# A two-layer decoder: the order of the two halves between the first cross-attention and the first expert layer

### What does this kernel compute?

```python
x = x + _L0_attn_ref(_layernorm(x), ...)
x = x + _L0_xattn_ref(_layernorm(x), ctx_768, ...)
x = x + _L0_ffn_ref(_layernorm(x), ...)
...

def _L0_xattn_ref(image_features, text_features, Wq, bq, Wk, bk, Wv, bv):
    query = jnp.einsum('bqi,ih->bqh', image_features, Wq) + bq
    key = jnp.einsum('bkt,th->bkh', text_features, Wk) + bk
    value = jnp.einsum('bkt,th->bkh', text_features, Wv) + bv
    scores = jnp.einsum('bqh,bkh->bqk', query, key) * scale
    weights = jax.nn.softmax(scores, axis=-1)
    return jnp.einsum('bqk,bkh->bqh', weights, value)

def _L0_ffn_ref(x, gate_w, w1, b1, w2, b2, w3, b3, sw1, ...):
    scores = jax.nn.softmax((xt @ gate_w.T), axis=-1)
    top_vals, top_idx = lax.top_k(scores, TOP_K)          # 2 of 8
    combine = jnp.sum(one_hot(top_idx, N_EXPERTS) * top_vals[..., None], axis=1)
    for each expert:                                      # dense, all tokens
        h = jax.nn.silu(xt @ W1 + B1) * (xt @ W3 + B3)
        acc = acc + c[:, None] * (h @ W2 + B2)
    z = jax.nn.silu(xt @ sw1 + sb1) * (xt @ sw3 + sb3) @ sw2 + sb2
    return acc + z
```

### What does the change do?

The call lists of the four engines are reordered; no function, shape or instruction changes. On GpSimd half 0's root of norm 2 goes before half 1's root of norm 1. On VectorE half 0's residual add, moments, norm and the gate's subtraction each go before half 1's counterparts. On TensorE half 0's transposes go before half 1's; then half 0's first third product and its gate stand before half 1's queries, and half 0's first product stands before half 1's scores. ScalarE swaps the two copies to `XT` and the two exponentials.

```diff
--- before.py
+++ after.py
@@ -537,8 +537,8 @@
                 nc.gpsimd.tensor_tensor(e, e, per_row(sm[:, t, 2, :], S), ALU.mult).then_inc(c_prob, 1)
 
             root(1, 0)
+            root(2, 0)
             root(1, 1)
-            root(2, 0)
             root(2, 1)
             add_part(0, 0, 0)
             add_part(0, 0, 1)
@@ -1190,13 +1190,13 @@
             keys_values1(5)
             keys_values1(6)
             keys_values1(7)
+            transpose_xn(2, 0, 7)
             transpose_xn(1, 1, 6)
-            transpose_xn(2, 0, 7)
+            up0_third(0, 0)
+            gate(0)
             cross0_q(1)
-            up0_third(0, 0)
+            up0_first(0, 0)
             cross0_scores(1)
-            gate(0)
-            up0_first(0, 0)
             up0_third(0, 1)
             cross0_transpose(1)
             cross0_values(1)
@@ -1661,11 +1661,11 @@
             keys_values1(5)
             keys_values1(6)
             keys_values1(7)
+            copy_xt(2, 0, 7)
             copy_xt(1, 1, 6)
-            copy_xt(2, 0, 7)
             cross0_q(1)
+            gate_exp(0)
             cross0_exp(1)
-            gate_exp(0)
             cross0_copy(1)
             silu(0, 0)
             silu(0, 1)
@@ -2204,13 +2204,13 @@
             cross0_prob(0)
             sums_inverse(1)
             add_attention(1)
-            ln_moments(1, 1)
             cross0_add(0)
             ln_moments(2, 0)
+            ln_moments(1, 1)
+            ln_apply(2, 0)
             ln_apply(1, 1)
-            ln_apply(2, 0)
+            gate_sub(0)
             cross0_sub(1)
-            gate_sub(0)
             cross0_prob(1)
             gate_sum(0)
             gate_first(0)
```

### What did one profiled run look like?

How to read it: one execution, slowest core, us unless ns; L and a number is a source line. 1 busy time by engine, 2 the same in 40 slices (tenths; PEclk the granted TensorE clock), 3 DMA queues, 4 the chain that set the end, 5 groups by cost and what they waited for, 6 DMA issues and landing times.

```text
span 251.2 us, 5580 instructions
## 1 busy us (share of the span) xinstructions
PE 235.4 (94%) x2036; PEld 158.7 (63%) x2041; DVE 172.5 (69%) x574; ACT 142.2 (57%) x297; POOL 79.1 (32%) x137
## 2 busy tenths in 40 slices
PE   8997899999899999999998899999798999999995
PEld 8546577765454666665664545497676576579765
DVE  5472899855958724644326999788645888778995
ACT  0756698953345759765764366665565635433360
POOL 4897910010110656438583131282410000000000
PEclk9999999999999999999999999999999999999999
DMA  4888960406900000000000000000000000000002
GB/s 135 177 194 244 305 168 3 133 36 159 271 2 0 3 3 0 1 0 3 0 1 3 0 1 3 0 5 3 4 0 4 0 0 0 3 1 0 3 0 84
DMA packets 22343, 12.23 MB, mean 49 GB/s; under 512 B 11320, under 2 KB 21309, under 8 KB 22317
## 3 DMA queue, kind: packets, MB, share of 16 engines
q1 hardware_dynamic: 21277, 11.53, 16.8%
q0 software_dynamic: 80, 0.20, 0.8%
q10 hardware_dynamic: 960, 0.16, 0.4%
HBM read 8.74 MB, written 3.15 MB: 47 GB/s over the span
## 4 chain that ended last, share of the span: by engine, by line
PE 48%; DVE 2%; ACT 2%; issue 1%; POOL 0%; DVEq 0%
PE bank L1060 11%; PE bank L1072 10%; PE bank L982 3%; PE bank L1045 3%; PE bank L943 2%; PE bank L963 2%; PE bank L1032 2%; PE bank L924 2%; PE bank L682 1%; PE bank L685 1%; PE bank L1018 1%; PE bank L911 1%; PE bank L1008 1%; PE bank L792 1%; PE bank L660 1%
## 5 line engine op out<-in xcount | busy, mean ns | idle before, releaser
L448 POOL TENSOR_TENSOR rs<-rs,halves 128x4 f32<-128x4 f32 x14 | 14.3, 1022 | 78.0 <-DVE rs L1841 62.1
L524 POOL TENSOR_TENSOR X<-X,att 128x128 f32<-128x128 f32 x72 | 30.6, 460 | 13.1 <-ACT att L1533 13.1
L1060 PE MATMUL bank<-XT,Wb 128*128 128x512 f32 x64 | 29.6, 597 | 0.0
L2001 DVE SCALAR_TENSOR_TENSOR att<-bank,cols,att 128x512 f32<-128x512 f32 x18 | 13.5, 749 | 22.6 <-ACT att L1522 16.6
L1072 PE MATMUL bank<-Wb,att 128*128 128x128 f32 x224 | 27.4, 278 | 0.0
L1072 PEld LDWEIGHTS bank<-Wb,att 128*128 128x128 f32 x224 | 25.9, 192 | 1.5 <-issue 0.8
L1573 ACT ACTIVATE att<-bank 128x512 f32<-128x512 f32 x32 | 18.0, 601 | 8.3 <-PE bank L1060 8.1
L1533 ACT ACTIVATE att<-bank,comb 128x128 f32<-128x128 f32 x72 | 20.2, 379 | 4.1 <-PE bank L943 3.8
L943 PEld LDWEIGHTS bank<-W2a,att 128*128 128x128 f32 x144 | 18.2, 191 | 6.2 <-issue 4.3
L1522 ACT ACTIVATE att<-bank,cols 128x512 f32<-128x512 f32 x18 | 12.6, 698 | 12.8 <-DVE att L2001 7.4
L1581 ACT ACTIVATE big<-bank 128x512 f32<-128x512 f32 x14 | 8.4, 597 | 18.9 <-PE bank L1072 18.9
(11 more groups left out here) (233 smaller groups left out, 476.8 us busy)
## 6 DMA issues: line engine op xcount, KB each, us to landing
o_scratch<-big SPq DMA_DIRECT2D x2, 512.0 KB, 2.8
Wb<-in_L_ffn_W SPq DMA_DIRECT2D x1, 1024.0 KB, 5.5
Wb<-in_L_ffn_W SPq DMA_DIRECT2D x8, 128.0 KB, 5.2
X<-in_x SPq DMA_DIRECT2D x2, 256.0 KB, 3.1
k_scratch<-QKVT SPq DMA_DIRECT2D x1, 512.0 KB, 4.1
q_scratch<-QKVT SPq DMA_DIRECT2D x1, 512.0 KB, 5.0
Wb<-k_scratch SPq DMA_DIRECT2D x1, 512.0 KB, 4.9
v_scratch<-QKVT SPq DMA_DIRECT2D x1, 512.0 KB, 6.7
```

Of the source, the lines that this page charges most:

```text
L448: nc.gpsimd.tensor_tensor(rs[:, 0, cut], rs[:, 1, cut], halves[:, :], ALU.pow).then_inc(l_root[h], 1)
L524: nc.gpsimd.tensor_tensor(X[:, h * HT + t, :], X[:, h * HT + t, :], part0[:, i % 2, t, :], ALU.add).then_inc(f_acc, 1)
L1060: mm(bank[i % 4][:, :], W1b[:, e, f * P:(f + 1) * P], XT[:, half(h)], start=True, stop=True).then_inc(m_up, 1)
L2001: V.scalar_tensor_tensor(hid0[:, i % 2, :], bank[2 + i % 2][:, :], cols[:, 14 + e:15 + e], sil0[:, :], ALU.add, ALU.mult).then_inc(f_h, 1)
```

### What were the times without the change?

| what | before |
|---|---|
| median of 3 runs | 253.0 us |
| the runs | 254.51, 253.0, 252.87 us |
| span of the profiled execution, first to last instruction | 251.2 us |
| instructions | 5580 |
| TensorE matmul busy | 235.4 us (94%) |
| TensorE weight load busy | 158.7 us (63%) |
| VectorE busy | 172.5 us (69%) |
| ScalarE busy | 142.2 us (57%) |
| GpSimd busy | 79.1 us (32%) |
| mean granted TensorE clock | 1.000 |

### What happened to the run time?

Run time went up by 0.83%.

| what | before | after |
|---|---|---|
| median | 252.99 us (7 runs) | 254.77 us (7 runs) |
| lowest to highest | 252.76 to 254.51 us | 254.62 to 256.30 us |
| ratio to before | | 1.0083, 95% interval 1.0053 to 1.0114 |
| the profiled execution's own time | not listed | 254.72 us |
| span of the profiled execution | 251.2 us | 253.0 us |

The change costs 1.78 us.

A forecast was written before the change was run, and what follows sets the result against it. TensorE was taken to set the pace, nearly gapless afterwards, so the first expert's delay counts. Half 1's scores 2.15 us later, nothing given back: 253.0 + 2.1 = 255.1 us, range 253.3 to 256.4.

The forecast's parts named there:

- both sets of transposes end at the same time in either order: TensorE, before the expert products: the second set of transposes ends unchanged whichever half goes first; little moves there.
- the third product and the gate, 1.1 and 1.06 us: TensorE, ahead of half 1's queries: both products run first, so queries start near 73.8 us instead of 71.80.
- the third product begin at 71.6 us: TensorE, after VectorE's eight norm instructions, which end near 71.6 us: half 0's third product comes first, then the gate.
- the scores behind the first product, at 75.85 us: TensorE, half 1's scores: they wait behind the first product and start near 75.85 instead of 73.70, 2.15 us later.
- the copy of the queries covered: ScalarE's copy of half 1's queries (0.8 us) is hidden by the 1.1 us first product, saving nothing on the chain.
- the early gate gains nothing: VectorE and ScalarE: the gate's sum stays behind the whole softmax, the first silu behind the transposed probabilities' copy; no gain.
- The stall of about 1.5 us at half 1's transposes: TensorE during half 1's softmax: only a third product (about 1.1 us) fills the 3.2 us, leaving about 1.5 us stalled.
- Nothing gives the time back: Expert phase: first down product comes about 2.15 us later, and TensorE, packed afterwards, recovers none of it.
- The way to the other side, slack in the expert phase: Rival, expert phase: slack there absorbs the shift and the time ends at 252.5 us; no chance of its own given.

### Why was the prediction right, and where a term was off?

The prediction said 255.1 us, a loss of 2.1 us; measured were 254.77 us, a loss of 1.78 us.

**The main cause of the outcome** is that half 1's cross-attention starts 1.78 us later, and that TensorE's list has the next expert products behind that half's transposes and values, so that they hang on its end. In the trace the queries start at 73.58 us instead of 71.80, the softmax of half 1 ends 1.78 us later, and the expert layer begins and ends 1.8 us later. Other orders of the same calls bear it out: with the scores 0.99 us behind the kernel before the time grew by 0.9 us, with 1.78 us (the change) by 1.78 us, and with 2.64 us by 2.75 us, while making the gate's weights ready 1.64 us earlier won nothing. Two parts were taken apart. With only the order of the norms, transposes and copies changed, the kernel took 254.07 us: about 1.0 us, because half 1's copy is now the second, which ends at 72.71 us, and the queries wait for it. With the third product in front of the queries as well, but the gate behind them, it took 253.94 us: the third product is free, being what TensorE does during that wait. The gate in front of the queries makes up the rest, 0.8 us, as long as its slot (72.78 to 73.58 us). That run had the first product behind the scores as well, but from the queries to the scores it took 1.88 us with it and 1.90 us in the change, so the first product cost nothing.

**That both sets of transposes end at the same time in either order** was right for TensorE (0.11 us later), but the prediction took it as a step of no account. It charged the third product and the gate, 1.1 and 1.06 us, against the start of the queries, and nothing against the order of the norms. That the sum of the two comes near is luck: the third product (71.91 to 72.78 us) happens to end with the wait that it hides (the copy ends at 72.71 us), and either would have held the queries to about the same time. The runs put the cost elsewhere: on the copy's order, 1.0 us, and on the gate, 0.8. With the norms left as before and the products in front of the queries, the loss in order is 2.75 us (255.70 against 252.95 us, with six matmuls of constants in TensorE's stall, at full clock), so behind such queries the new order of the norms even saves 0.9 us (the changed kernel with the same matmuls took 254.79 us at best).

**The size was off by 0.33 us, and the terms by more, with opposite signs.** The prediction read 1.1 and 1.06 us from merged rows as the time that the products hold TensorE; by the starts of the next products it is 0.87 and 0.80 us, together 0.49 us less. It let the third product begin at 71.6 us, at the end of the norms, and it began at 71.91 us. And it put the scores behind the first product, at 75.85 us, calling the copy of the queries covered. Their weight loads were still idle for 0.76 us until that copy, which ended at 75.42 us, and the first product ran under it: the scores began at 75.48 us.

**That the early gate gains nothing** was right. VectorE takes the gate's maximum at 73.77 us, against 75.46 us before, but its queue has the rest behind half 1's softmax, and ScalarE's has the first silu behind half 1's probabilities. Moving the gate's sum and first choice into VectorE's gap made the weights ready 1.64 us earlier, and the two executions at full clock took 254.56 and 254.96 us, no better than the change. VectorE then waited 1.35 us for the silu. The chain to that silu holds a table load of 1.28 us on ScalarE, in both orders, behind the exponentials of the softmax. The Trainium skill, page "ScalarE: Activation LUTs", section "What ACT_TABLE_LOAD costs", gives about 1283 ns for one; the trace agrees, with 1.28 us. The same section of the Trainium skill adds about 1380 ns for a drain to every switch; here no such time shows, as the copy in front ends 0.02 us ahead of the load and the silu starts 0.02 us behind it.

**The stall of about 1.5 us at half 1's transposes** was foretold and came, 1.49 us. It is where the loss shows on TensorE (busy 2.03 us between 76 and 80 us, against 3.53 before): the gate and the first product, which ran behind the scores before, are already done. With six matmuls of constants in it, the changed kernel took 254.79 us at best, and the following step began no earlier. Whether a later product of the experts, placed there, would win the time back was not run.

**Nothing gives the time back**, as predicted: from the first gated product at 82.2 us to the end of the span the lag stays at 1.8 us. The way to the other side, slack in the expert phase, did not show: TensorE is busy for all of the 4 us from 80 to 84 us in both kernels.

### What carries over to other kernels?

When two halves pass through the same queue one after the other, "which goes first" is not neutral though the pair ends at the same time: the first copy out is the one whose chain gets a head start. Here half 1's chain was the longer (queries, copy, scores, softmax, transposes, values, and only then the next expert products), and giving it the second copy cost 1.0 us while TensorE took its queries first. Where TensorE took half 0's products first, the same swap saved 0.9 us (255.70 against 254.79 us at best, both with the stall filled). So the copies belong in the order in which TensorE takes the halves. Put a product that nobody needs yet into a wait that is there anyway, and not in front of the step that the wait is for: the gate was free one place later and cost 0.8 us, its full slot, one place earlier. Read what a product costs from the start of the next one, since a merged row is longer than its slot.

### What did the runs show of the hardware that was not expected?

TensorE's clock was part of the price of one order. With the queries late and the norms as before, all six executions had a mean granted clock of 0.993 or less, and in the trace the granted clock fell from 1.00 to 0.50, from 2.4 to 1.2 GHz, at about 80.6 us, behind waits of 0.69 us at 72.7, 1.50 us at 79.7 and 0.47 us at 80.6 us, and came back at 84 us. With six matmuls of constants in the longest wait the scores, transposes and values began within 0.04 us of where they had, five of six executions had a clock of 1.0, and the best took 255.66 us instead of 256.85. The two kernels ran on different chips, so a part of the chip in this is not ruled out. The Trainium skill, page "TensorE: Matmul & The Clock Gate", section "What's actually happening", says that half rate is the default and that activity releases the throttle; the trace agrees as far as it goes: the clock falls behind the waits, and it is back at 1.00 at 84 us, after TensorE was busy without a gap from 81 us on.

A stall doesn't always bring this on: the profiled execution of the change has one of 1.49 us in the same place and the clock stays at 1.00 throughout that stretch, while three of its seven executions have a mean clock of 0.992 or 0.993 and take 256.05 to 256.30 us. Where in those the clock was low isn't recorded. With the same TensorE order and the gate's sum moved ahead on VectorE, the profiled execution shows it: 0.50 from about 79.5 us, behind a wait of 1.56 us at 78.9 us, to about 82.9 us. Why one execution falls and another doesn't stays open.
